# Even front phases, paired first slots, and depthwise bands reloaded from DRAM

**Profile.** One profiled execution on the slowest core, in us unless ns is written; L12 is line 12 of the kernel. 1 busy time (PEld: TensorE's weight loads), 2 busy tenths in 40 slices (PEclk: granted clock), 3 DMA queues, 4 the chain that ended last, 5 costly groups with the idle time before them and its releaser, 6 DMA issues.

```text
span 9506.8 us, 193289 instructions
## 1 busy us (share of the span) xinstructions
PE 8186.9 (86%) x68304; PEld 4586.6 (48%) x68304; DVE 5347.7 (56%) x7025; ACT 3770.0 (40%) x5412; POOL 3690.3 (39%) x2637
## 2 busy tenths in 40 slices
PE   1999999999368898898989898898989889898996
PEld 1444444444245455555545555555555555554542
DVE  2222222222257676767767676766767676776762
ACT  0101110110245555555555555555555545555541
POOL 2112211221144454545444444544444444544441
PEclk5999999999589999999999999999999999999998
DMA  5464556543155898989888898989888898998898
GB/s 94 71 106 82 84 99 106 91 84 55 45 125 140 243 256 254 259 255 254 261 247 249 256 259 249 257 253 265 253 249 254 253 252 255 253 262 250 254 290 315
DMA packets 1295485, 1934.06 MB, mean 203 GB/s; under 512 B 113473, under 2 KB 901057, under 8 KB 1278081
## 3 DMA queue, kind: packets, MB, share of 16 engines
q1 hardware_dynamic: 1073408, 1280.71, 55.1%
q10 hardware_dynamic: 221184, 641.83, 21.1%
HBM read 1141.36 MB, written 780.93 MB: 202 GB/s over the span
## 4 chain that ended last, share of the span: by engine, by line
issue 37%; POOL 25%; PE 6%; DVE 3%; DMA 2%; ACT 1%; SPq 0%; POOLq 0%; ACTq 0%; DVEq 0%
POOL gs L852 15%; POOL y L847 7%; POOL xn L841 3%; PE dw L1184 2%; DMA yt<-Y 1%; PE front L1143 1%; DVE cw L1007 1%; PE pd L1203 1%; PE front L1153 1%; PE pd L1199 0%; PE mid L1169 0%; DVE f L1036 0%; DVE g L1058 0%; SPq L743 0%; DMA xin<-xs 0%
## 5 line engine op out<-in xcount | busy, mean ns | idle before, releaser
L1184 PE MATMUL dw<-ct,cw 128*128 128x363 f16 x18432 | 3267.9, 325 | 0.0
L852 POOL TENSOR_TENSOR gs<-g,gs 128x1104 f16<-128x1104 f32 x768 | 1853.9, 2414 | 2431.2 <-ACT gs L941 2431.2
L1184 PEld LDWEIGHTS dw<-ct,cw 128*128 128x128 f16 x18432 | 1695.3, 99 | 1368.1 <-issue 496.1
L569 PE MATMUL psC<-xn,c_Wc 128*128 (+1 forms) x9216 | 2041.7, 384 | 132.7 <-DVE img L508 89.4
L1058 DVE TENSOR_TENSOR g<-dw,g 128x363 f32<-128x363 f32 x2304 | 1198.5, 529 | 607.9 <-PE dw L1184 470.4
L847 POOL TENSOR_TENSOR y<-unfolded,y 128x512 f16<-128x512 f32 x768 | 1048.4, 1388 | 1237.8 <-ACT y L929 1237.8
L569 PEld LDWEIGHTS psC<-xn,c_Wc 128*128 128x128 f16 x9216 | 902.3, 98 | 1260.6 <-issue 132.8
L935 ACT ACTIVATE g<-mid,c_w1g 128x363 f32<-128x363 f32 x2304 | 1175.6, 557 | 805.1 <-PE mid L1169 706.3
L941 ACT ACTIVATE gs<-g 128x1104 f16<-128x1104 f32 x768 | 861.0, 1121 | 1533.9 <-DVE g L1058 1411.6
L1007 DVE TENSOR_TENSOR cw<-c_tabs,c_cmask 128x1024 f16<-128x1024 f16 x768 | 1320.0, 1719 | 0.0
L508 DVE TENSOR_TENSOR img<-psC,img 128x512 f32<-128x512 f32 x256 | 176.7, 690 | 1578.8 <-PE psC L569 1302.2
(11 more groups left out here) (98 smaller groups left out, 5573.1 us busy)
## 6 DMA issues: line engine op xcount, KB each, us to landing
Gd<-gs SPq DMA_DIRECT2D x768, 552.0 KB, 6.3
gt<-Gd ACTq DMA_DIRECT2D x768, 552.0 KB, 6.4
ct<-Y SPq DMA_DIRECT2D x384, 576.0 KB, 10.1
Y<-y SPq DMA_DIRECT2D x768, 264.0 KB, 9.0
yt<-Y ACTq DMA_DIRECT2D x768, 264.0 KB, 8.2
img<-in_x SPq DMA_DIRECT2D x32, 2048.0 KB, 24.1
raw<-in_x SPq DMA_DIRECT2D x64, 1024.0 KB, 18.0
xs<-img SPq DMA_DIRECT2D x128, 512.0 KB, 9.9
```

What stands on the lines that cost most here:

```text
L569: last = nc.tensor.matmul(psC[:, p, :], a["Wc"][:, wi, si * 4 + kw, :], view(xn[b][:], di * (RP + 2) * FR_W + (c * 4 + si) * FR_W + kw, [[ ...
L852: nc.gpsimd.tensor_tensor(gs[S % 3][:, 1], g[S % 2][:], gs[S % 3][:, 0], ALU.subtract).then_inc(glo, 1)
L1184: last = nc.tensor.matmul(dw[:, b, 0:NB], cw[S % 3][:, wi, q, :], view(ct[G % 3][:], s * Y1W + b * NB + (q // 2) * TP + q % 2, [[1, NB]]), ...
```

**Starting point.**

| what | value |
|---|---|
| median of 3 runs | 9515.73 us (9506.77 to 9524.1) |
| the profiled execution: its own time, its span | 9508.92 us, 9506.8 us |
| TensorE (PE), VectorE (DVE) busy over the span | 8186.9 us (86%), 5347.7 us (56%) |
| ScalarE (ACT), GpSimd (POOL) busy | 3770.0 us (40%), 3690.3 us (39%) |
| DVE building `cw`, 768 times | 1320.0 us, 1719 ns each |
| stretch 5000 to 5840 us: PE, DVE busy | 748.87 us, 582.16 us of 840 us |
| the same stretch: granted clock, DMA share, GB/s | 0.96, 0.89, 254 |
| stretch 9100 to 9300 us: DMA share, GB/s | 1.00, 316 |

**Computes.**

```python
x = _conv(gn(x), w_in, 0, 1)                       # 64 -> 192, 1x1
xf = jnp.fft.rfft2(patches_16x16(x)) * fft_w       # filter each patch
x = patches_back(jnp.fft.irfft2(xf, s=(16, 16)))
x1 = _conv(x, w1, 0, c); x3 = _conv(x, w3, 1, c); x5 = _conv(x, w5, 2, c)   # depthwise
g = gelu(x1)
out = _conv(concat([g * x3, g * x5, x1]), w_out, 0, 1)     # 576 -> 64, 1x1
```

**Patch.** Four things: (1) the front's second phases move from units 3 and 8 of a half to 3 and 7, and the projection's steps from units 0, 5, 8 to 4, 6, 8 (0, 3, 5, 8 to 1, 4, 6, 8 in every fifth half); (2) the first image's slots ahead of the loop run in pairs, with a second set of buffers made of tiles that are idle then (`mid`, `gt[0]`, `res`), and its normalisation is interleaved with them; (3) VectorE builds the bands in the first image only, and each is stored to DRAM (256 KB a subgroup, 2,048 bytes a partition); (4) for each following image the sync queue loads each subgroup's bands two ahead, behind the gates' store.

```diff
-STEP_AT = {... for H in range(1, 16) for v in ((0, 3, 5, 8) if H % 5 == 0 else (0, 5, 8)))}
+STEP_AT = {... for H in range(1, 16) for v in ((1, 4, 6, 8) if H % 5 == 0 else (4, 6, 8)))}
...
+        spare = {1: Spare(front=mid[:], fx=view(gt[0][:], ...), f32=view(res[0][:], ...), tmp=..., even=...),
+                 0: Spare(front=front[:], fx=fx[:], f32=f32[:], tmp=tmp[:], even=even[:])}
+        def early(n, F):
+            return isinstance(n, int) and n == 0 and F < 3
+        def held(n, F, s):
+            return s % 2 if early(n, F) else 0
+        def back(n, F):
+            return 2 if early(n, F) else 1
...
+            def bands_store(S):
+                sp.wait_ge(cwr, S + 1)
+                sp.sem_inc(issued, 1)
+                sp.dma_start(dram(a["Cd"], S * P * 1024, [[1024, P], [1, 1024]]),
+                             view(cw[S % 3][:], 0, [[1, 1024]])).then_inc(w_out[S % 3], 16)
+            def bands_load(n, S):
+                sp.wait_ge(cv, (n * 2 * NG + S - 2) * SUB)
...
+                sp.dma_start(view(cw[S % 3][:], 0, [[1, 1024]]),
+                             dram(a["Cd"], S * P * 1024, [[1024, P], [1, 1024]])).then_inc(w_in[S % 3], 16)
...
                             gates_store(*((n, S - 1) if S else (n - 1, 2 * NG - 1)))
+                        if isinstance(n, int) and n == 0:
+                            bands_store(S)
+                            if S >= 2 * NG - 2:
+                                bands_load(1, S + 2 - 2 * NG)
+                        elif S + 2 < 2 * NG:
+                            bands_load(n, S + 2)
+                        elif after:
+                            bands_load(n + 1, S + 2 - 2 * NG)
...
-                        if has_front and v in (3, 8):      # on PE, ACT and DVE
+                        if has_front and v in (3, 7):
...
-                        if v % 3 == 1 and (S + 2 < 2 * NG or after):
-                            bands((S + 2) % (2 * NG), n * 2 * NG + S + 2)
+                        if v % 3 == 1 and isinstance(n, int) and n == 0 and S + 2 < 2 * NG:
+                            bands(S + 2, S + 2)
...
-                    pe.wait_ge(cwr, n * 2 * NG + S + 1)
+                    if isinstance(n, int) and n == 0:
+                        pe.wait_ge(cwr, S + 1)
+                    else:
+                        pe.wait_ge(w_in[S % 3], (n - 1) * (2 * NG // 3 * 16) + (S // 3 + 1) * 16)
...
-                for s in range(8):
-                    expand(0, F, s)
-                    inverse(0, F, s)
+                for pair in range(4):
+                    for s in range(2 * pair, 2 * pair + 2):
+                        expand(0, F, s)
+                    for s in range(2 * pair, 2 * pair + 2):
+                        inverse(0, F, s)
```

More of the change, by code:

```diff
@@ L15 @@
+from collections import namedtuple
 from contextlib import ExitStack
@@ L50 @@
 STEPS = 16 * KC
-STEP_AT = {at: t for t, at in enumerate((H, v) for H in range(1, 16) for v in ((0, 3, 5, 8) if H % 5 == 0 else (0, 5, 8)))}
+STEP_AT = {at: t for t, at in enumerate((H, v) for H in range(1, 16) for v in ((1, 4, 6, 8) if H % 5 == 0 else (4, 6, 8)))}
 Y1G = 16 * Y1W
@@ L60 @@
 SPLITS = ((0, 0), (0, 1), (1, 0))
+Spare = namedtuple("Spare", "front fx f32 tmp even")
 def view(ap, off, dims, parts=None, p0=0):
@@ L627, in stage2 @@
         pd = ps("pd", [P, 512])
+        spare = {1: Spare(front=mid[:], fx=view(gt[0][:], 0, [[GW, 2], [512, 2], [1, 512]]),
+                          f32=view(res[0][:], 0, [[512, 2], [1, 512]]), tmp=view(res[0][:], 1024, [[512, 2], [1, 512]]),
+                          even=view(res[1][:], 0, [[1, 512]])),
+                 0: Spare(front=front[:], fx=fx[:], f32=f32[:], tmp=tmp[:], even=even[:])}
         zpad = sem("pads_zeroed")
@@ L649, in stage2 @@
         cwr = sem("bands_built")
+        w_out = [sem(f"bands_stored{b}") for b in range(3)]
+        w_in = [sem(f"bands_in{b}") for b in range(3)]
         x1 = sem("x1_aligned")
@@ L690, in mirrored, with unfolded @@
             return view(ap, 31 * 16 + 3, [[-16, 32], [4, 4], [-1, 4]])
-        def unfolded(e):
-            return tmp[:, e, :].rearrange("p (x a b) -> p x a b", x=16, a=2)
+        def unfolded(e, b):
+            return spare[b].tmp[:, e, :].rearrange("p (x a b) -> p x a b", x=16, a=2)
+        def early(n, F):
[4 more added lines that the diff above has]
+            return 2 if early(n, F) else 1
         def slot_no(n, F, s):
@@ L754, in tiles @@
                                                 [[Y1P, 16], [2 * Y1W, 8], [1, 2 * Y1W]])).then_inc(c_in[G % 3], 16)
+            def bands_store(S):
[5 more added lines that the diff above has]
+                sp.wait_ge(cv, (n * 2 * NG + S - 2) * SUB)
+                if isinstance(n, int) and n == 1:
+                    for b in range(3):
+                        sp.wait_ge(w_out[b], 2 * NG // 3 * 16 if S else 15 * 16)
+                sp.sem_inc(issued, 1)
+                sp.dma_start(view(cw[S % 3][:], 0, [[1, 1024]]),
+                             dram(a["Cd"], S * P * 1024, [[1024, P], [1, 1024]])).then_inc(w_in[S % 3], 16)
             def gates_store(n, S):
@@ L846, in unfold_low @@
                     pool.wait_ge(yhi, 2 * filt_no(n, F, s) + e + 1)
-                    last = nc.gpsimd.tensor_tensor(placed(s, 1, e), unfolded(e), placed(s, 0, e), ALU.subtract)
+                    last = nc.gpsimd.tensor_tensor(placed(s, 1, e), unfolded(e, held(n, F, s)), placed(s, 0, e), ALU.subtract)
                 last.then_inc(ylo, 1)
@@ L907, in turned @@
                 act.wait_ge(pa, Q + 1)
-                until(act, pb, Q)
-                nc.scalar.activation(fx[:, 0], front[:], ACT.Copy).then_inc(ahi, 1)
+                until(act, pb, Q + 1 - back(n, 0))
+                b = spare[held(n, 0, s)]
+                nc.scalar.activation(b.fx[:, 0], b.front, ACT.Copy).then_inc(ahi, 1)
             def spectrum(n, s):
                 act.wait_ge(pb, slot_no(n, 0, s) + 1)
-                nc.scalar.activation(patches(0, s), front[:].rearrange("p e (x f) -> p e x f", x=4), ACT.Copy).then_inc(bhi, 1)
+                nc.scalar.activation(patches(0, s), spare[held(n, 0, s)].front.rearrange("p e (x f) -> p e x f", x=4), ACT.Copy).then_inc(bhi, 1)
             def filtered(n, F, s):
                 act.wait_ge(fm, filt_no(n, F, s) + 1)
-                until(act, pb, slot_no(n, F, s))
-                nc.scalar.activation(fx[:, 0], f32[:], ACT.Copy).then_inc(ahi, 1)
+                until(act, pb, slot_no(n, F, s) + 1 - back(n, F))
+                b = spare[held(n, F, s)]
+                nc.scalar.activation(b.fx[:, 0], b.f32, ACT.Copy).then_inc(ahi, 1)
             def evens(n, F, s):
                 act.wait_ge(pb, slot_no(n, F, s) + 1)
-                until(act, freed, slot_no(n, F, s))
-                nc.scalar.activation(even[:], front[:, 0, :], ACT.Copy).then_inc(bhi, 1)
+                until(act, freed, slot_no(n, F, s) + 1 - back(n, F))
+                b = spare[held(n, F, s)]
+                nc.scalar.activation(b.even, b.front[:, 0, :], ACT.Copy).then_inc(bhi, 1)
             def unfold_high(n, F, s):
@@ L928, in unfold_high @@
                 for e in range(2):
-                    nc.scalar.activation(placed(s, 0, e), unfolded(e), ACT.Copy).then_inc(yhi, 1)
+                    nc.scalar.activation(placed(s, 0, e), unfolded(e, held(n, F, s)), ACT.Copy).then_inc(yhi, 1)
             def gelu(n, S, b):
@@ L981, in body @@
                         norm(n + 1, first + 1)
[L983 to L986, removed]
-            for s in range(8):
-                turned(0, s)
-                spectrum(0, s)
-            for F in range(1, 3):
[L991 to L994, removed]
+            for qq in range(5):
+                if qq < 4:
+                    scale(0, qq)
+                    norm(0, 2 * qq)
+                    norm(0, 2 * qq + 1)
+                if qq:
+                    for s in range(2 * qq - 2, 2 * qq):
+                        turned(0, s)
+                    for s in range(2 * qq - 2, 2 * qq):
+                        spectrum(0, s)
+            for F in range(1, 3):
+                for pair in range(4):
+                    for s in range(2 * pair, 2 * pair + 2):
+                        filtered(0, F, s)
+                    for s in range(2 * pair, 2 * pair + 2):
+                        evens(0, F, s)
+                    for s in range(2 * pair, 2 * pair + 2):
+                        unfold_high(0, F, s)
             bodies(act, body)
@@ L1006, in bands @@
                 until(dve, cv, (use - 2) * SUB)
+                until(dve, w_out[S % 3], S // 3 * 16)
                 nc.vector.tensor_tensor(view(cw[S % 3][:], 0, [[128, 8], [4, 32], [1, 4]]),
@@ L1024, in turned_low @@
                 dve.wait_ge(ahi, operand_no(n, 0, s))
-                nc.vector.tensor_tensor(fx[:, 1], front[:], fx[:, 0], ALU.subtract).then_inc(ready, 1)
+                b = spare[held(n, 0, s)]
```

(76 more changed lines are left out.)

**Predicted.** The prediction took the DMA engines to bound the loop: at share 0.97 a 436 us period, losing 170 us over some 14 images against 110 us saved at the start, about 60 us slower: 9570 us, range 9390 to 9740 us.

**After the run.** New time over old: 1.0519, so slower.

The changed kernel takes 10008.41 us (median of 4 runs, 10001.09 to 10021.12) against 9515.83 us for the kernel before on the same chip: a ratio of 1.0519, 95% interval 1.0506 to 1.0532. It is 5.2% slower. The profiled execution of after has a span of 10000.7 us.

A forecast was written before the change was run, and what follows sets the result against it.

The forecast's parts named there:

- the load's price: In the image loop: at a DMA share of 0.97 the period is 436 us, 12 us over some 14 images, 170 us.
- conv will sometimes wait for bands: In the loop, loads of bands sometimes land too late for conv, as landings of 6.4 to 10.1 us lengthen; no separate size.
- roughly 12 us of lead: In the loop, each load of bands, issued behind the gates' store, has roughly 12 us against landings of 6.4 to 10.1 us.
- The DMA engines become the limit: In the loop, DMA work of 423 us an image fills today's 424 us period, so TensorE's gain can't be cashed.
- The 44 us of engine time an image: In the loop, 48 band loads an image occupy all 16 DMA engines for 44 us, on top of 379 us.
- the 423 us that the prediction took for a floor: In the loop, DMA engine time an image with the band loads: 44 us on top of 379 us.
- The start: Ahead of the loop, paired filter slots, the spectrum pass and interleaved normalisation save 110 us in all, directly on the path.
- TensorE's waits for the front tile: In the loop, waits of 57.8 + 28.9 us in 1280 us, or 29 us an image, should mostly go.
- the even phases: In the loop, evenly placed front phases should mostly remove TensorE's front-tile waits, 29 us an image.
- VectorE's relief: In the loop, VectorE loses 48 builds of 1.72 us, 82 us an image, but was not the limit.

**Why the prediction was right on the side and wrong on the size.**

**The main cause.** The change is 5.2% slower because TensorE waits for the reloaded bands, 784 us in the loop's fourteen middle images (56 us each), and it waits because six times an image the sync queue issues eight stores of filtered images in one burst of about 12 us. The load of bands behind the burst is issued in the median 3.0 us before TensorE is ready for it and lands 13.0 us after its issue; 84 of the 88 waits, 782 of the 784 us, are for such loads. With the same transfers and only those stores spread over four subgroups, the kernel took 9306 us in place of 10009 us on the same chip, 0.9775 of the kernel before, and the waits fell from 165 to 27 us in a stretch of 1280 us. The account of a middle image closes: 56.0 us of waits for bands came in, TensorE's other waits fell from 45.7 to 23.2 us, and its busy time rose by 4.2 us, together 37.7 us; the image became 37.6 us longer. The busy time is the first number behind the stretch's length, of the fourteen images before and after:

```profile
3101.80:9026.30 5924.50, 5282.37 (x51522) 3151.12 (x51521) 4123.80 (x5041) 3061.32 (x4594) 2847.72 (x1570) 0.96 0.89 254
```

```profile
3009.70:9460.30 6450.60, 5341.01 (x51520) 3157.05 (x51519) 3121.87 (x4368) 3064.18 (x4594) 2607.05 (x1570) 0.92 0.90 261
```

**The step that failed: the load's price.** The prediction gave the late load a mention ("conv will sometimes wait for bands", with "roughly 12 us of lead" against landings of 6.4 to 10.1 us) and put nothing for it into the sum; it priced the loop by the DMA engines' share: a period of 436 us, 12 us more an image, 170 us in all. The loop's middle images became 37.6 us longer each, 526 us in all, and the last image 57.5 us. The 12 us of lead are right for a load that doesn't stand behind a burst (12.6 us in the median). They leave out that the same queue issues the stores of the filtered images, eight at once: the load behind those has 3.0 us and takes 13.0 us to land, a wait of some 10 us, six times an image. The burst could be read from the trace of the kernel before, where it took 11.7 us in the median (96 bursts); one of them, in the sync queue's timeline:

```profile
5174.20 11.79 SPq L743 DMA_DIRECT2D Y<-y  x8
```

What could not be read there is its price, since nothing urgent stood behind the burst then: the tiles that follow it were issued two groups (four subgroups) ahead. That the change came out slower, as forecast, is in part luck: the forecast loss was to come from full DMA engines, and it came from the place of a load in its queue.

**The DMA engines as a limit: wrong.** "The DMA engines become the limit" did not happen. Their share in the changed kernel is 0.90, against 0.89 before, while TensorE waits. With 94% of the loads' bytes taken away the kernel still took 1.040 of the kernel before on its chip, with the same waits (159.8 for 163.8 us). The 44 us of engine time an image was a fair size: VectorE was left to build the bands in every image, once without any stores and loads of bands and once with them, the loads going into scratch that nobody reads. Share times period went from 0.89 x 431.8 = 384 to 0.97 x 437.3 = 424 us, 40 us more. But that cost 5.6 us an image, since the engines had the room, and the 423 us that the prediction took for a floor is none: with the stores spread an image took 415.2 us with all bytes, at a share of 0.96. With the loads used five subgroups after their issue the share was 0.99 and an image took 422.2 us; whether the engines were a limit in that run was not tested.

**The start: right.** The prediction took 110 us off the start, for slots in pairs and an interleaved normalisation; the loop begins 122.8 us earlier. Without any stores or loads of bands, and VectorE building them in every image as before, the kernel gained 107 us in all (ratio 0.9892), so the start is all that the rest of the change brought by itself.

**TensorE's waits for the front tile: right for the whole change, wrong for the even phases alone.** The prediction expected the even phases to free 29 us an image of TensorE's waits for the front tile (a gain that the DMA engines would then swallow), and nothing from VectorE's relief. With VectorE building the bands in every image, and none stored or loaded, the wait of the first phase went from 57.8 to 6.5 us in a stretch of 1280 us, but that of the second phase rose from 9.0 to 95.2 us. It came down to 59.1 us when VectorE no longer built bands (loads used five subgroups after their issue), which made an image 9.5 us shorter (422.2 for 431.8 us), to 39.5 us with the stores spread, and to 26.0 us in the change itself, there probably in part hidden by the waits for bands. VectorE was not the limit by its busy share, but it sat on the path of the second phase.

**Smaller terms.** Image 0 is 30.7 us longer. A store of bands has to be out before VectorE may build into that buffer again, and VectorE waited 26.6 us for that in six waits. This too is the burst: with the filtered images' stores spread the wait was 0.2 us and image 0 took 399.9 us, against 422.3 in the change on the same chip. Image 15 is 57.5 us longer, and TensorE waits 58.2 us for bands in it; with the stores spread 28.2 us of that remain, so there the burst is not all of it. And after a wait TensorE runs at a lower clock for some microseconds: windows of after around the wait that ended at 5173.73 (the column before the last two is the granted clock; the DMA columns of such short stretches are not used here):

```profile
5155.00:5164.00 9.00, 9.00 (x101) 5.69 (x99) 4.54 (x7) 5.26 (x8) 5.48 (x3) 1.00 1.17 211
...
5174.00:5178.00 4.00, 4.00 (x18) 1.98 (x16) 0.54 (x1) 0.00 (x0) 0.00 (x0) 0.60 0.85 290
5178.00:5184.00 6.00, 6.00 (x63) 3.63 (x64) 4.26 (x6) 2.79 (x4) 0.00 (x0) 1.00 0.07 26
```

Before the wait the clock is 1.00, which is 2.4 GHz; after 9.64 us of idleness it is 0.60 from 5174 to 5178 us, a mix of 1.2 and 2.4 GHz, and then 1.00 again. The sixteen depthwise matmuls there took 4.33 us, where sixteen took 2.65 us just before the wait, 1.7 us more for this wait. Over the fourteen middle images the price is smaller: TensorE's busy time rose by 4.2 us an image in all, at six such waits. The Trainium skill, TensorE: Matmul & The Clock Gate, Part 1, says that the throttled clock is the default and that activity releases it; the trace agrees in this place (0.60 in the stretch behind the gap, 1.00 in the next).

**What stays open.** Why the run with the stores spread beats the run with five subgroups of lead (0.9775 against 0.981 of the kernel before, on two chips) was not tested; the bursts may also have delayed other transfers of that queue. That a load lands late behind a burst is not due to its own bytes: one of 16 KB took 13.9 us there in the median and 5.8 us elsewhere. But how much of that is waiting for the burst's own transfers, and how much for the tiles and gates issued in between, was not separated.

**What to carry to other kernels.**

A load that is put into a queue inherits that queue's order: before an on-chip computation is replaced by a load, list what the queue issues between two such loads, and look for the longest burst, not for the mean time to landing or the mean DMA share. Here it stood in the trace before the change already, with nothing urgent behind it. If there is one, split it around the urgent load, or issue the load early enough to outlast it; here either one turned 5% slower into about 2% faster than the kernel before. And where two phases of one pipeline are spread evenly over time, check the wait of the second as well as that of the first: here it shrank only once the engine between them had less to do.

**What the runs showed of the hardware.**

- Issuing is not free in time on the queue's side: eight stores of 264 KB with short rows took 12.13 us to issue, 1.5 us each (11.7 us in the median of the 96 bursts of the changed kernel), against 0.4 us for the load of bands and 0.6 us for the gates' store just before them. Right behind the burst one store of gates took 1.90 us and one load of tiles 2.86 us to issue.
- The size of a transfer hardly sets its landing in a full queue: bands of 16 KB landed in 6.0 us in the median, of 256 KB in 7.4 us; right behind a burst it was 13.9 and 13.0 us. The Trainium skill, DMA: Bandwidth & Descriptors, section "Two DMAs through the same engine are not ordered", says that within one queue of one SDMA engine descriptors start in order but are pipelined; a small load that lands nearly as late as a large one in the same place agrees with that.
- DMA busy time is not a fixed price per byte. In the same stretch of 1680 us the changed kernel's sync queue took 61.2% x 16 x 1680 us / 165,633 packets = 99 ns a packet; with the stores spread it was 66.4% x 16 x 1680 us / 186,555 = 96 ns, and on the other queue 151 and 140 ns (28.9% for 51,559 packets, 29.2% for 56,047), at nearly the same sizes. A floor worked out from such shares is only good to some per cent.
